# Attention products in groups of three slots, and the keys' parts stored chunk by chunk

**Profile.** How to read it: one execution, slowest core, us unless ns; L and a number is a source line. 1 busy time by engine, 2 the same in 40 slices (tenths; PEclk the granted TensorE clock), 3 DMA queues, 4 the chain that set the end, 5 groups by cost and what they waited for, 6 DMA issues and landing times. The chain is left out here.

```text
span 1082.9 us, 23755 instructions
## 1 busy us (share of the span) xinstructions
PE 938.9 (87%) x8545; PEld 542.9 (50%) x8674; DVE 738.9 (68%) x1932; ACT 679.5 (63%) x1371; POOL 394.0 (36%) x551
## 2 busy tenths in 40 slices
PE   2557568999999999999999999999999999997593
PEld 1234335555655565556555655565556544443372
DVE  6022378677877787778777877788778888882353
ACT  1234335777777777776777778767876766676110
POOL 5445432452245324433443244324432210110155
PEclk9579799999999999999999999999999999999697
DMA  6484773376227632673276327641653111121320
GB/s 198 122 266 147 242 232 105 97 236 202 89 90 227 210 102 90 214 221 103 74 230 207 118 66 227 204 132 58 197 191 100 41 54 42 46 80 35 77 80 17
DMA packets 129751, 148.01 MB, mean 137 GB/s; under 512 B 13154, under 2 KB 115147, under 8 KB 127331
## 3 DMA queue, kind: packets, MB, share of 16 engines
q1 hardware_dynamic: 123555, 141.06, 41.6%
q10 hardware_dynamic: 4800, 3.42, 1.0%
q0 software_dynamic: 1280, 2.01, 0.5%
HBM read 91.28 MB, written 55.00 MB: 135 GB/s over the span
## 5 line engine op out<-in xcount | busy, mean ns | idle before, releaser
L911 DVE TENSOR_REDUCE mx<-bank 128x1 f32<-128x512 f32 x768 | 502.1, 686 | 134.1 <-PE bank L1105 107.0
L777 ACT ACTIVATE pr<-bank 128x512 f32<-128x512 f32 x832 | 469.1, 602 | 186.3 <-PE bank L1105 176.3
L1105 PE MATMUL bank<-qs,ks_raw 128*128 128x256 bf16 x1664 | 309.3, 273 | 14.1 <-issue 7.2
L1105 PE MATMUL bank<-ks_raw,qs 128*128 128x512 bf16 (+1 forms) x895 | 262.5, 330 | 16.2 <-DVE mx L911 12.1
L691 POOL TENSOR_TENSOR zp<-zp,smx 128x512 f32<-128x512 f32 x128 | 132.9, 1039 | 288.2 <-DVE smx L958 288.2
L1105 PE MATMUL bank<-pr,vb 128*9 128x256 f32 x3328 | 221.6, 380 | 1.7
L1105 PEld LDWEIGHTS bank<-qs,ks_raw 128*128 128x128 bf16 x1664 | 155.1, 98 | 107.6 <-ACT pr L777 23.6
L1105 PEld LDWEIGHTS bank<-ks_raw,qs 128*128 128x128 bf16 x1024 | 88.8, 97 | 149.9 <-DVE mx L911 113.8
L958 DVE CUSTOM_DVE_ANT_0 zp<-bank,bias_raw 128x256 f32<-128x256 f32 x256 | 97.8, 419 | 94.8 <-PE bank L1105 63.4
L1105 PEld LDWEIGHTS bank<-pr,vb 128*9 128x9 f32 x3328 | 68.9, 90 | 94.7 <-issue 37.9
L818 ACT ACTIVATE pT<-bank 128x512 f32<-128x512 f32 x128 | 76.8, 600 | 31.5 <-PE bank L1161 31.5
(11 more groups left out here) (181 smaller groups left out, 890.5 us busy)
## 6 DMA issues: line engine op xcount, KB each, us to landing
d_rel<-qe SPq DMA_DIRECT2D x128, 256.0 KB, 3.5
bias_raw<-d_rel SPq DMA_DIRECT2D x64, 512.0 KB, 4.6
ks_raw<-d_k SPq DMA_DIRECT2D x96, 300.8 KB
d_k<-kp SPq DMA_DIRECT2D x24, 401.0 KB, 5.2
ctxs<-in_ctx_dram SPq DMA_DIRECT2D x8, 768.0 KB, 5.3
sq<-d_sq SPq DMA_DIRECT2D x32, 144.0 KB
sk<-d_sk SPq DMA_DIRECT2D x96, 48.0 KB
qs<-d_q SPq DMA_DIRECT2D x32, 144.0 KB
```

The lines of the kernel that those rows point to most:

```text
L777: nc.scalar.activation(pr[:, n % NPR, :], b_sc[n % 3][:, :], ACT.Exp, scale=SCALE).then_inc(s_ex, 1)
L911: nc.vector.tensor_reduce(mx4[:, h, st, c % NFC:c % NFC + 1], bank[:, 0:CH], AX, ALU.max).then_inc(s_mr, 1)
L1105: return nc.tensor.matmul(dst, lhsT, rhs, start=start, stop=stop, skip_group_check=shared)
```

**Timings so far.**

- median of three executions: 1084.06 us
- the profiled execution, its own time: 1085.02 us
- the profiled execution, its span: 1082.9 us
- TensorE busy, whole span: 938.9 us (87%)
- VectorE busy: 738.9 us (68%)
- ScalarE busy: 679.5 us (63%)
- GpSimd busy: 394.0 us (36%)
- DMA, whole span: 148.01 MB, mean 137 GB/s

**Task.**

```python
def _L0_xattn_ref(Q, K, V, Wq, Wk, Wv, Wo):
    q = _split(Q @ Wq.T)          # 8 x 16 heads x 256 x 8
    k = _split(K @ Wk.T)          # 8 x 16 heads x 1601 x 8
    v = _split(V @ Wv.T)
    scores = jnp.einsum('bhsd,bhtd->bhst', q, k) / jnp.sqrt(jnp.float32(DIM_K))
    attn = jax.nn.softmax(scores, axis=-1)
    out = jnp.einsum('bhst,bhtd->bhsd', attn, v)
    ...

x = _layernorm(x + _L0_attn_ref(x, ...))
x = _layernorm(x + _L0_xattn_ref(x, ctx_1024, ctx_1024, ...))
x = _layernorm(x + _L0_ffn_ref(x, ...))
```

**Modification.**

`attend` is called for three slots at a time (four triples and one single for 13 slots, where there were six pairs and one single), and there are eight places for probabilities, not six. To make room, the keys' bf16 parts are kept for two chunks of the context in turn, not for all four, and each chunk is stored when it is split, by three DMAs of its own; there are two semaphores for these stores. The plan's estimate of TensorE's work in a slot follows the new groups, which shifts some units between slots.

```diff
-        at(k0 + 28, "kstore", b)
+        for c in range(NCH):
+            at(k0 + (15, 17, 26, 28)[c], "kstore", b, c)
...
-        if 0 <= j < STEPS and j % TT % 2:
-            te += 2 * PRODUCT + TURN
-        if 0 <= j < STEPS and j % TT == TT - 1 and TT % 2:
-            te += PRODUCT + TURN
+        if 0 <= j < STEPS and j % TT % 3 == 2:
+            te += 3 * PRODUCT + TURN
+        if 0 <= j < STEPS and j % TT == TT - 1:
+            te += PRODUCT * (TT % 3) + TURN
...
-        kp = sb("kp", [P, NP, TP], bf16)
+        kp = sb("kp", [P, 2, NP, KC], bf16)
...
-        NPR = 6
+        NPR = 8
...
-        s_kd = sem("k_parts_stored")
+        s_kd = [sem("k_parts_stored_even"), sem("k_parts_stored_odd")]
...
+        def key_columns(c):
+
+            return C0[c + 1] - C0[c] + (TP - TK if c == NCH - 1 else 0)
...
                 if name == "kstore":
+                    n = key_columns(arg)
                     for c in range(NP):
-                        sp.wait_ge(s_kp, 16 * b + 12 + (1, 3, 4)[c])
-                        store_part(b, d_k, kp[:, c, :], c, s_kd)
+                        sp.wait_ge(s_kp, 16 * b + 4 * arg + (1, 3, 4)[c])
+                        sp.dma_start(d_k[b, :, c, :, C0[arg]:C0[arg] + n].rearrange("d h s -> h d s"),
+                                     kp[:, arg % 2, c, 0:n]).then_inc(s_kd[arg % 2], 16)
                 if name == "kload":
-                    sp.wait_ge(s_kd, 16 * NP * (b + 1))
+                    for c in range(2):
+                        sp.wait_ge(s_kd[c], 16 * NP * (NCH // 2) * (b + 1))
...
                 if name == "ksplit":
                     wait_kept(pool, "kp", b, arg)
-                    if arg == 0:
-                        wait_past(pool, s_kd, 16 * NP * b)
-                    n = C0[arg + 1] - C0[arg] + (TP - TK if arg == NCH - 1 else 0)
+
+                    wait_past(pool, s_kd[arg % 2], 16 * NP * (NCH // 2 * b + arg // 2))
+                    n = key_columns(arg)
                     split(pool, nc.gpsimd, s_kp, 16 * b + 4 * arg, k32[:, arg % 2, 0:n], rest[:, 0:n],
-                          lambda a: kp[:, a, C0[arg]:C0[arg] + n])
+                          lambda a: kp[:, arg % 2, a, 0:n])
...
                 t = j % TT
-                if t % 2:
-                    attend(j - 1)
-                if t % 2 or t == TT - 1:
-                    attend(j)
+                if t % 3 == 2 or t == TT - 1:
+                    for i in range(t % 3, -1, -1):
+                        attend(j - i)
```

**Outcome.** Slower: a run takes 3.9% more time than it did.

The changed kernel takes 1127.26 us (median of four executions, 1127.16 to 1128.43), the kernel before beside it 1084.98 us: a ratio of 1.0391, 95% interval 1.0371 to 1.0410. It is 42 us slower.

The account below looks back on a forecast made before the run. The prediction took TensorE to bound the kernel from about 200 to 900 us. It summed 1084 - 13.4 (turns saved) + 4 (longer bursts) to about 1075 us, range 1067 to 1089 us, faster with chance 0.71.

Parts of the forecast that it names:

- The turns saved: On TensorE, 64 turns into the products and out again go, some 0.21 us each: 13.4 us less.
- What comes back: ScalarE's exponentials and VectorE's maxima arrive in longer bursts: an estimated 0.03 us for each of 160 groups, 4 us.
- TensorE bounds the kernel, busy 95.95 of 100 us: From about 200 to 900 us, what TensorE streams at full clock sets the time; ScalarE has room.
- The other side: Exponentials fall behind between products; each of 128 triples waits 0.2 us: 25.6 us back, 1096 us; chance of slower 0.20.
- The stores: Keys' stores, four times as many and smaller, go out early: nothing, or a microsecond or two in the opening.

**Why the prediction was wrong.**

The forecast was 1075 us, 9 us faster; the kernel took 1127.26 us, 42 us slower.

**The main cause is the grouping in triples: 30.3 us.** With pairs put back, the plan of the units with them, and all else of the change kept, the kernel took 1096.98 us against 1127.26 us, and a batch of the middle 109.84 us, as before the change, against 113.44 us. Products are not only work; they are what TensorE does while other engines finish a step that its next instruction needs. It takes its matmuls in the order of the plan, so when that step is late it stands, 0.95 us at one transpose where a pair of products stood before. Seven groups to a quad cover more such places than five. (What the plan's shifted units cost without the triples was not tried.)

- *The turns saved.* The prediction took 0.21 us for a turn into the products and out, 64 turns, 13.4 us. A turn is the switch from score matmuls into a group of products and out again. Its size was right: a triple took 1.42 us to the next matmul where 1.41 us was worked out. But the saving never reached the end of the kernel.
- *What comes back.* This is the step that failed: longer bursts of work for ScalarE and VectorE were priced at an assumed 0.03 us for each of 160 groups, put down as 4 us (the product is 4.8). With the 13.4 us of turns counted as saved, the triples gave back 30.3 + 13.4 = 44 us. Three kinds of waits stand out in the traces, though the list of TensorE's waits shows less than half of it: over one batch of the middle it grew from 3.0 to 5.1 us, where 3.6 us of loss and 1.7 us of saved turns are to be found. Where the rest lies stays open.
  - *A bare dependent step.* The last units of a quad's maxima and the transpose of their result used to have a pair of products between them, 0.98 us in which VectorE finished. With triples ending at slots 2, 5, 8, 11 none stands there: TensorE waited 12.0 us for that result between 215 and 995 us (13 times), where the kernel before has 0.2 us.
  - *What goes with it.* In the same stretch TensorE waited 7.0 us for ScalarE to free a side bank (its copies of the relative scores, `qe`), also new. ScalarE itself waited 5.9 us there for the same transposes, where the kernel before has no such wait. In the trace with the triples shifted by a slot, so that one stands before the transpose, the first wait is down to 0.2 us and the second is gone; with the transpose moved two slots later the first is gone and the second 3.4 us. ScalarE's own wait is gone in both. So at least a good part of the second followed from the first.
  - *Units faster than VectorE.* Units are the scores whose maxima VectorE takes. Without products TensorE writes them for two slots in a row, into two banks, and waits for VectorE's reductions: 10.6 us against 4.9 us. With the triples shifted it was 18.1 us; with reductions over half of the columns 3.8 us.
- *None of these alone is the loss.* Moving the transpose two slots behind the next triple gave back 1.1 of the 3.6 us a batch, shifting the triples 0.8, as other waits grew in their place. Against pairs with the same short reductions, triples lost 2.2 us a batch; with short reductions and shifted triples together 0.8 us. The two together thus took away 2.8 of the 3.6 us. The 0.8 us left, and why the 1.7 us of turns in a batch do not show even then, stay open: the waits left are small and spread over several tiles.
- *TensorE bounds the kernel, busy 95.95 of 100 us.* Only in part: with half of the columns left out of VectorE's maxima the kernel with pairs and chunked stores took 21 us less (1096.98 to 1076.01 us), though TensorE's work stayed. And the busy share does not measure what is at stake: while each batch of the middle took 3.3% longer (113.44 / 109.84), the busy share fell only to 94.11. The Trainium skill says so (Perfetto Trace Analysis, "Identifying the Most-Contended Engine"): how long matmuls are busy tells little of the distance to the roofline, since they are pipelined. The trace agrees; the share of weight loads, which that section names in its place beside the rate of arithmetic, fell from 56.03 to 55.51 and shows as little here. The time between two copies of quad outputs showed the loss to a hundredth of a microsecond.
- *The other side.* It was seen as exponentials that fall behind, 0.2 us for each of 128 triples, 1096 us. The direction was right and the engine wrong: between 215 and 995 us TensorE's list of waits has none for probabilities; 28.8 of its 36.9 us are for steps of VectorE. The size was too small as well: 1127.26 us lies far above 1096 us.
- *The stores.* "Nothing, or a microsecond or two in the opening" was a second miss. With pairs, the chunked stores alone left the kernel at 1096.98 us, about 11 us over the kernel before; the first quad was done at 212.43 us, not 200.22 us, and nothing was lost later. One store for three parts gave back only 2.7 us of the first quad's 13.1 us, so the number of issues is the small part. In the trace the loss comes in two steps. The first batch's stores now stand ahead of the first loads of the self-attention's bias, and from there the sync engine's queue is 4 to 5.4 us late. Then it stands at the first store of the second batch's keys until GpSimd's split is done at 110.5 us; a load that went out at 93.51 us goes at 111.19 us, and a bias load 10.3 us late in all. VectorE's waits for the bias from 50 to 145 us grew from 31.4 to 41.4 us. That the place of the stores causes this is read from the trace; it was not tried alone. The Trainium skill (Trainium Architecture — The Big Picture, "Inside one NeuronCore") says that each engine has its own instruction stream and that only semaphores tie them together; the trace agrees, for the store waits on GpSimd's semaphore until 110.5 us. The trace also shows that what stands behind such a wait in the sync engine's stream waits too, though it needs nothing of what is waited for: the load was of the first batch's keys, the split of the second's.

**What to carry to other kernels.**

Before grouping work on the engine that bounds, look at what each piece of that work stands in front of: if the next instruction needs a result of another engine, the piece hides that engine's time, and to move it away shows it. Price a regrouping by the chains that lose their cover, not by the switches that it saves. And a store that is issued earlier, on a queue that takes its work in order as the sync engine's did here, is also a wait put earlier: see what stands behind it, above all in the opening, where here all of its cost arose.

**What the runs showed that was not expected.**

- A wait taken away can come back elsewhere: with the transpose of the maxima moved, its 12.0 us of waits went from the list, the waits for the normalised rows rose from 6.2 to 12.3 us, and a batch gained 1.1 us only.
- The sync engine needs about 0.6 us to issue one of these stores (three in 1.87 us, at 42.73 us after the change), for 100 KB each. One issue of all three parts took it about as long (0.58 us).
- The list of waits understates VectorE's part: with pairs and chunked stores TensorE waited for units only 4.9 us by its list, and yet half of the columns left out of the maxima took 21 us from that kernel, some 17 us of it after the first quad. One reason stands in the rows of the triples. Idle times in the list begin at modelled ends of matmuls; of the wait for `nmx` at 562.77 us it shows 0.95 us, while the four matmuls ahead of it started at 561.21 us and such four take 0.43 us to the next, which leaves 1.13 us.
